# A mixture-of-experts decoder block in float32: expert 0's second unit is loaded behind the last context rows and split by GpSimd, and the fourth item's columns go among the first rows

## The diff under test

Expert 0's four units are loaded one by one: unit 0 between the last pair's rows, units 1 to 3 behind them. GpSimd, after it has built the constants, casts and subtracts unit 1 instead of ScalarE and VectorE, and the counts that others wait for are adapted (`splits_before`). The columns of item 3 are issued among the first rows, and a second part of rows behind them.

```diff
+BY_POOL = 1
...
         def weights_arrived(eng, u):
             e, part = u // IC, u % IC // (IC // 2)
             if e == 0:
-                eng.wait_ge(first_in[max(0, u - 1)], 16)
+                eng.wait_ge(first_in[u], 16)
...
+        def splits_before(u):
+            return u - (u > BY_POOL)
...
-            def load_first(piece):
-                c = (slice(0, 2 * CCOLS), slice(2 * CCOLS, 3 * CCOLS), slice(3 * CCOLS, WCOLS))[piece]
-                sp.dma_start(first[:, c], wffn[0][:, c]).then_inc(first_in[piece], 16)
+            def load_first(u):
+                c = chunk_cols(u)
+                sp.dma_start(first[:, c], wffn[0][:, c]).then_inc(first_in[u], 16)
...
             load_rows(0, 0)
+            load_columns(3, 0)
             load_rows(1, 0)
-            load_rows(0, 1)
-            for part in range(SB):
-                load_columns(3, part)
+            load_columns(3, 1)
+            load_columns(3, 2)
             sp.dma_start(wo[:, :, :], wproj[:, 2]).then_inc(wo_in, 16)
             sp.dma_start(rws[:, :, :], rw).then_inc(rw_in, 16)
-            for b, part in ((1, 1), (0, 2), (1, 2)):
+            for b, part in ((0, 1), (1, 1), (0, 2), (1, 2)):
                 load_rows(b, part)
...
                 if part == 0:
                     load_first(0)
-            load_first(1)
-            load_first(2)
+            for u in range(1, IC):
+                load_first(u)
...
@@ gpsimd, behind the constants @@
+            weights_arrived(pool, BY_POOL)
+            pool.tensor_copy(whi[0][:, chunk_cols(BY_POOL)], packed(BY_POOL)).then_inc(pool_hi, 1)
+            pool.wait_ge(pool_hi, 1)
+            pool.tensor_tensor(wlo[0][:, chunk_cols(BY_POOL)], packed(BY_POOL),
+                               whi[0][:, chunk_cols(BY_POOL)].bitcast(F32), ALU.subtract).then_inc(pool_lo, 1)
...
@@ scalar @@
-            for u in range(2):
-                split_hi(u)
+            split_hi(0)
...
@@ vector @@
-            for u in range(2):
-                split_lo(u)
+            split_lo(0)
...
@@ tensor @@
             def gate(s):
                 u, t = STEPS[s]
-                pe.wait_ge(whi_done, u + 1)
-                pe.wait_ge(wlo_done, u + 1)
+                if u == BY_POOL:
+                    pe.wait_ge(pool_lo, 1)
+                else:
+                    pe.wait_ge(whi_done, splits_before(u) + 1)
+                    pe.wait_ge(wlo_done, splits_before(u) + 1)
```

More of the change, by code:

```diff
@@ L187, in build @@
         rws_ready = sem("rws_ready")
-        first_in = [sem(f"first_in_{piece}") for piece in range(3)]
+        first_in = [sem(f"first_in_{u}") for u in range(IC)]
         wo_hi_ready, wo_lo_ready, oT_lo_ready = sem("wo_hi_ready"), sem("wo_lo_ready"), sem("oT_lo_ready")
@@ L211, in build @@
         sw_done, hid_done, hhi_done, hlo_done = sem("sw_done"), sem("hid_done"), sem("hhi_done"), sem("hlo_done")
+        pool_hi, pool_lo = sem("pool_hi"), sem("pool_lo")
         whi_done, wlo_done, down_done = sem("whi_done"), sem("wlo_done"), sem("down_done")
@@ L313, in load_expert @@
                 else:
-                    sp.wait_ge(whi_done, IC * (e - TSLOTS + 1))
-                    sp.wait_ge(wlo_done, IC * (e - TSLOTS + 1))
+                    sp.wait_ge(whi_done, splits_before(IC * (e - TSLOTS + 1)))
+                    sp.wait_ge(wlo_done, splits_before(IC * (e - TSLOTS + 1)))
                 load_ring(item, wffn[e], part)
@@ L659, in split_lo @@
             def split_lo(u):
-                dve.wait_ge(whi_done, u + 1)
+                dve.wait_ge(whi_done, splits_before(u) + 1)
                 dve.tensor_tensor(wlo[u // IC % 2][:, chunk_cols(u)], packed(u),
```

## The computation

```python
# x: 8 x 56 x 256, ctx: 8 x 1500 x 256
h = layernorm(x)
q, k_new, v_new = h @ wq.T, h @ wk.T, h @ wv.T
k, v = concat([ctx, k_new], 1), concat([ctx, v_new], 1)
x = x + softmax(q @ k.T / 16) @ v @ wo.T
h = layernorm(x)
w = top_p(softmax(h @ router_w.T), 0.9)         # tokens x 8
for e in range(8):                              # 512 hidden columns each
    x = x + (silu(h @ gate_w[e].T) * (h @ up_w[e].T)) @ down_w[e].T * w[:, e:e + 1]
```

## Where the time went without the edit

| | us |
|---|---|
| median of 3 runs | 200.88 (200.41 to 200.92) |
| the profiled execution | 200.79 |
| its span in the profile | 199.0 |
| TensorE busy | 194.6 (98%) |
| VectorE busy | 133.8 (67%) |
| ScalarE busy | 92.6 (47%) |
| GpSimd busy | 1.7 (1%) |

### Its profile

How to read it: one execution, slowest core, us unless ns; L and a number is a source line. 1 busy time by engine, 2 the same in 40 slices (tenths; PEclk the granted TensorE clock), 3 DMA queues, 4 the chain that set the end, 5 groups by cost and what they waited for, 6 DMA issues and landing times.

```text
span 199.0 us, 3339 instructions
## 1 busy us (share of the span) xinstructions
PE 194.6 (98%) x1194; PEld 161.0 (81%) x1194; DVE 133.8 (67%) x297; ACT 92.6 (47%) x194; POOL 1.7 (1%) x11
## 2 busy tenths in 40 slices
PE   8999999999999999999999999999999999999993
PEld 7846846546556759999999999999999999999993
DVE  0577352346548687696878867887877878878743
ACT  2315546306306675494545534535436345364440
POOL 3000000000000000000000000000000000000000
PEclk9999999999999999999999999999999999999998
DMA  6999999999999999601888692069189860000003
GB/s 230 380 415 409 403 406 407 408 407 410 404 409 415 407 414 416 263 0 7 27 237 134 173 185 12 3 246 112 8 282 77 27 27 0 0 3 0 0 3 92
DMA packets 11312, 41.09 MB, mean 206 GB/s; under 512 B 1376, under 2 KB 2592, under 8 KB 11296
## 3 DMA queue, kind: packets, MB, share of 16 engines
q1 hardware_dynamic: 11168, 40.76, 66.1%
q10 hardware_dynamic: 128, 0.11, 0.2%
HBM read 39.03 MB, written 0.46 MB: 198 GB/s over the span
## 4 chain that ended last, share of the span: by engine, by line
PE 86%; DMA 8%; SPq 3%; DVE 1%; issue 0%; POOL 0%; POOLq 0%
PE scores L946 30%; PE ptb L984 18%; PE ob L946 8%; DMA rows<-ctx_n 8%; PE scores L1082 8%; PE ob L1059 6%; SPq L298 2%; PE tail L854 2%; PE ptb L846 2%; PE mb L864 1%; PE mb L1045 1%; PE ob L911 1%; PE ptb L875 1%; DVE rows L839 1%; PE mb L911 1%; PE ob L901 1%
## 5 line engine op out<-in xcount | busy, mean ns | idle before, releaser
L490 ACT CAST hhi<-rows 128x448 fp32r<-128x448 f32 (+1 forms) x33 | 18.3, 555 | 49.9 <-DVE rows L771 48.0
L776 DVE TENSOR_TENSOR hlo<-rows,hhi 128x448 fp32r<-128x448 f32 (+1 forms) x33 | 20.1, 611 | 16.5 <-ACT hhi L490 16.2
L946 PE MATMUL scores<-x2hi,whi 128*128 128x448 f32 (+1 forms) x114 | 29.6, 341 | 0.0
L946 PE MATMUL scores<-x2hi,wlo 128*128 128x448 f32 (+1 forms) x114 | 29.3, 338 | 0.0
L946 PE MATMUL scores<-x2lo,whi 128*128 128x448 f32 (+1 forms) x114 | 29.2, 337 | 0.0
L662 DVE TENSOR_TENSOR wlo<-ring,whi 128x768 fp32r<-128x768 f32 x28 | 26.8, 958 | 2.2
L403 ACT CAST whi<-ring 128x768 fp32r<-128x768 f32 x28 | 23.2, 830 | 0.0
L1059 PE MATMUL ob<-rows,probsT 125*56 125x256 f32 x192 | 22.0, 381 | 0.2 <-DMA rows<-ctx_n 0.2
L984 PE MATMUL ptb<-hhi,whi 128*128 128x448 f32 x60 | 21.8, 363 | 0.0
L984 PE MATMUL ptb<-hhi,wlo 128*128 128x448 f32 x60 | 21.7, 362 | 0.0
L984 PE MATMUL ptb<-hlo,whi 128*128 128x448 f32 x60 | 21.6, 360 | 0.0
(11 more groups left out here) (207 smaller groups left out, 256.6 us busy)
## 6 DMA issues: line engine op xcount, KB each, us to landing
rows<-ctx_n SPq DMA_DIRECT2D x24, 512.0 KB, 12.7
ring<-ctx_t SPq DMA_DIRECT2D x24, 500.0 KB, 8.2
ring<-wffn SPq DMA_DIRECT2D x14, 768.0 KB, 12.5
rows<-w32T SPq DMA_DIRECT2D x6, 224.0 KB, 11.2
front<-xw SPq DMA_DIRECT2D x1, 768.0 KB, 4.4
first<-wffn SPq DMA_DIRECT2D x1, 768.0 KB, 15.6
first<-wffn SPq DMA_DIRECT2D x2, 384.0 KB, 15.7
wkv<-wproj SPq DMA_DIRECT2D x1, 512.0 KB, 10.3
```

The lines of the kernel that those rows point to most:

```text
L490: act.copy(hhi[u % 2][:, t], hid[u % 2][:, t]).then_inc(hhi_done, 1)
L776: dve.tensor_tensor(hlo[u % 2][:, t], hid[u % 2][:, t], hhi[u % 2][:, t].bitcast(F32), ALU.subtract).then_inc(hlo_done, 1)
L946: ins = mm(dst, w[k], xx[:, k, t], start=n == 0, stop=n == 3 * KD - 1)
```

## Measured

Change in run time: +0.76%.

The changed kernel takes 202.28 us (median of 5 runs, 202.10 to 202.88) against 200.90 us before in 5 runs: ratio 1.0076, 95% interval 1.0056 to 1.0096. It is slower by 0.8%. The profiled execution took 202.28 us, its span 200.5 us (199.0 before), with the granted clock again at full speed.

A forecast was written before the change was run, and what follows sets the result against it. The prediction took TensorE to bound the kernel where the change acts. A TensorE stall of about 0.8 us, the only term added to the time before, gave 201.7 us, with a range of 200.5 to 202.4 us.

The forecast's parts named there:

- The last rows come earlier and give back about 0.15 us.: TensorE's wait at 71.95 us for the last context rows: about 0.15 us back, only as far as next inputs allow.
- The limit that the prediction named: Next inputs come no sooner: the same bytes lie ahead of expert 0's fourth unit, so ScalarE's casts still wait for it.
- Taking one cast and one subtract off ScalarE and VectorE near 68 us frees no time of TensorE.: Around 68 us, 0.83 us leaves ScalarE and 0.96 us VectorE, where neither holds TensorE up.
- The moved columns cut no wait.: Issuing the columns at their new place was claimed to cut no wait of TensorE.
- GpSimd's cast takes 0.74 to 1.5 us and its subtract 0.96 to 1.92 us, ready well before 77.16 us.: GpSimd's unit lands near 71.9 us; its subtract ends between 73.6 and 75.3 us, before TensorE wants it at 77.16 us.
- VectorE may have to wait while GpSimd reads two operands.: If one engine waits while the other reads two operands, VectorE's subtracts at 73.68 us start up to 1.6 us late.
- "The danger is VectorE, whose two subtracts start at 73.68 us ... so it stalls by 0 to 1.5 us, about 0.8 us in the middle.": Late subtracts shift x2lo from 75.52 us; TensorE, taking it at 76.02 us, stalls 0 to 1.5 us.
- The middle: TensorE's stall for x2lo taken as about 0.8 us, within 0 to 1.5 us.
- the predicted path: GpSimd's reads delay VectorE's two subtracts from 73.68 us, these delay x2lo, and TensorE stalls for x2lo.
- the 0.1 us to spare: Slack with which TensorE takes x2lo at 76.02 us, before any delay of VectorE's subtracts stalls it.
- the predicted upper end of 1.6 us: Most that VectorE's two subtracts, due at 73.68 us, were expected to start late.

## Looking back

### Why the change made the kernel slower, and where the prediction missed

The main cause: while GpSimd reads SBUF, VectorE's instructions with two SBUF operands wait until GpSimd's instruction has ended. GpSimd's cast (0.82 us) and subtract (1.82 us) fell into the layernorm of the third pair, a chain of VectorE instructions on 112 single numbers each. Two of these took 0.86 and 1.68 us instead of 0.22 and 0.16 us and ended 0.01 and 0.02 us after the cast and the subtract, so the normalized tokens (`xn`) were written from 75.00 us instead of 73.15 us, and TensorE, which takes them next, stood still for 1.31 us, then 0.16 us more for their low part (`x2lo`). That makes the 1.4 us (202.28 us against 200.90 us). It is shown, not only argued: with GpSimd writing zeros in place of the cast and the subtract, so that it reads nothing, all else as changed, the kernel took 200.87 us (ratio to before 1.0006), and the small instructions under GpSimd's writes kept their 0.22 and 0.16 us. That VectorE's instructions with one SBUF operand would not wait is not shown: none ran under GpSimd's reads in these runs.

Point by point:

- *The last rows come earlier and give back about 0.15 us.* The wait did go, and the last weighted sums run on. But none of it is in the time: with GpSimd writing only, the kernel was no faster than before (200.87 us, 200.85). The limit that the prediction named held: the next inputs come no sooner. ScalarE casts units 2 and 3 no earlier than before (from 73.08 us in the changed kernel, 72.81 before), and in the kernel where GpSimd only writes, TensorE had gained 0.33 us and lost nearly all of it when it came to the scaled weighted sums (`on`), which ScalarE writes behind these casts.
- *Taking one cast and one subtract off ScalarE and VectorE near 68 us frees no time of TensorE.* Held: with GpSimd writing only, these two are off the engines as well, and the time is that of before.
- *The moved columns cut no wait.* Held; moved alone in the kernel before they gave 200.91 us (1.0009). Not foreseen was that the transfers' rate falls near 18.5 us (199 GB/s for one microsecond, 414 before). TensorE then waits 0.35 us for rows at 62.60 us. That the fall alone makes this wait is not shown: these rows landed 0.2 us later than before (62.5 us, 62.3), and TensorE came to this stretch 0.24 us earlier. With the columns moved alone it waited 0.30 us, though the rows landed at 62.0 us. The fall does not decide the result: with the columns put back the changed kernel still took 202.26 us (1.0074).
- *GpSimd's cast takes 0.74 to 1.5 us and its subtract 0.96 to 1.92 us, ready well before 77.16 us.* Held: 0.82 and 1.82 us, ready at 74.95 us. The subtract is 1.90 times VectorE's 0.96 us. The Trainium skill, "GPSIMD Engine Reference", section "Elementwise — side-by-side cycle accounting", gives a ratio of 1.96 for a two-input add; this trace is close to it.
- *VectorE may have to wait while GpSimd reads two operands.* The mechanism held, and it is wider: the cast, with one operand read, held VectorE up too (0.86 us instead of 0.22 us).
- *"The danger is VectorE, whose two subtracts start at 73.68 us ... so it stalls by 0 to 1.5 us, about 0.8 us in the middle."* This step failed, in its place and its size; its 0.8 us was the only term that the prediction added to the time before. The subtracts did not meet GpSimd at all: they ran from 75.33 us, after GpSimd had ended, in their usual 0.95 us each. The layernorm ahead of them was hit, and the prediction did not look at which VectorE instructions run from 71.9 us on, when GpSimd's unit lands. The stall was 1.31 us for `xn` and 0.16 us for `x2lo`, 1.47 us in place of 0.8 us. The middle stood for an end of GpSimd's work between 73.6 and 75.3 us. It ended at 74.95 us, with which the predicted path would have given about 1.2 us (74.95 - 73.68 us, less the 0.1 us to spare), an estimate; the rest came because `xn` still had to be written before the subtracts could start. That the subtracts started 1.65 us late, close to the predicted upper end of 1.6 us, is luck: another wait led there. So 201.7 us was forecast and 202.28 us measured.

The Trainium skill, "SBUF — State Buffer", section "Who interferes with whom", states that a VectorE instruction with two SBUF inputs contends with a GpSimd instruction that reads SBUF, not with one that only writes it, that the conflict is an exclusive lock, and that the order of issue decides who blocks. The traces agree where they can tell: 1.68 us instead of 0.16 us under GpSimd's subtract, which had started 0.16 us earlier, 0.16 and 0.22 us under its memset, and, with GpSimd held back until the layernorm was done, GpSimd's own subtract at 2.41 us instead of 1.82 us while VectorE's went first. Which came first at the instruction of 0.86 us is open: its row starts at 72.19 us, that of GpSimd's cast at 72.22 us.

Whether GpSimd could do this split at a moment when VectorE has no two-operand work was not tried. The run without reads, in which nothing is held up, bounds what it could win in this place: 0.1 us (the lower end of its interval is 0.9995).

### What to carry to other kernels

An idle GpSimd is not free help for VectorE: before giving it work that reads SBUF, list VectorE's two-operand instructions in that stretch, above all short ones in a chain on the critical path, since each can wait for the whole of a long GpSimd instruction. Work taken off an engine that holds nothing up pays nothing, whoever does it instead. A transfer whose issue waits for a late event should have enough bytes queued ahead of it to bridge that wait, if the rate is to hold; here the fall cost at most 0.4 us.

### What the runs showed of the hardware

- A VectorE instruction that reads little loses as much as one that reads much: one on 112 single numbers (0.16 us alone) took 1.68 us under a GpSimd subtract of 128 x 768 numbers, and a VectorE subtract of that size (0.96 us alone) took 2.57 us. Little of the small one's own time is added behind the wait: it ended 0.02 us after GpSimd's subtract.
- With GpSimd held back until the layernorm was done, the two engines took turns (1,095 ns, 2,407 ns, 2,572 ns), which gained nothing: two runs took 202.34 and 202.57 us, like the changed kernel, and two took 204.00 and 204.21 us at a lower mean granted clock (0.991 instead of 0.998).
- Where GpSimd only wrote, its second memset of 768 columns took 0.90 us against 0.74 us for the first. It began at 72.61 us, inside VectorE's normalizing multiply (72.42 to 72.83 us), which has a single tensor operand. That is one observation, and its cause was not tested.
